# Softmax sums of an attention stage: replicated by TensorE, spread by DMA, added by GpSimd alone

### What does this kernel compute?

```python
cp = leaky_relu(einsum('btd,cd->btc', representations, Wc) + bc)
q, k, v = ...                          # (B, T, 16, 8), (B, T, 16, 8), (B, T, 16, 64)
scores = einsum('bqhd,bkhd->bhqk', q, k) / SCALE
attn = softmax(scores, axis=-1)        # over 512 keys, no mask
out = einsum('bhqk,bkhd->bqhd', attn, v).reshape(B, T, 1024)
proj = leaky_relu(einsum('btv,dv->btd', out, Wo) + bo)
return representations + proj
```

### What does the change do?

The sums become products of 32 columns of `half_ones` (ones in 16 of them, zeros in 16) as weights, with the probabilities streaming past: query tile t goes to column tile t of TensorE, so that partitions 32t to 32t+15 of PSUM hold the sums of head 0 and the next 16 those of head 1. For pairs 0 to 6 of a row the three additions are made by GpSimd, and eight such products follow; the inverses (128x128 now) are copied by eight DMAs from one partition each to the 64 rows of a head in SBUF (`inv_rows`), and VectorE multiplies from there. The last pair has no additions: 32 products accumulate the four chunks in bank 0, and its spread stays on TensorE. Some waits name other semaphores accordingly.

```diff
+            def sum_rows(k, src, start, stop):
+                for e in range(2):
+                    for t in range(QT):
+                        last = T.matmul(PSUM[t * LANE:(t + 1) * LANE, k, 0:P], half_ones[:, 16 - 16 * e:48 - 16 * e],
+                                        src(e)[:, t * P:(t + 1) * P], start=start and e == 0, stop=stop and e == 1)
+                return last
+
             def sums(s):
-                pe.wait_ge(m_acc, b * PAIRS + s + 1)
-                pe.wait_ge(m_rows, a.stacks(b, min(s + 3, PAIRS)))
-                if s:
-                    pe.wait_ge(m_norm, b * PAIRS + s)
-                for t in range(QT):
-                    for e in range(2):
-                        at = e * SEQ + t * P
-                        last = T.matmul(PSUM[:, 7, 2 * t + e:2 * t + e + 1], acc01[s % 2][:, at:at + P], ones_col[:, :],
-                                        start=True, stop=True)
+                if s == PAIRS - 1:
+                    for c in range(QT):
+                        last = sum_rows(0, lambda e: a.probsT(s, c)[:, e, :], c == 0, c == QT - 1)
+                else:
+                    pe.wait_ge(m_acc, b * (PAIRS - 1) + s + 1)
+                    pe.wait_ge(m_rows, a.stacks(b, min(s + 3, PAIRS)))
+                    if s:
+                        pe.wait_ge(m_inv, b * PAIRS + s)
+                    last = sum_rows(7, lambda e: acc[s % 2][:, e * SEQ:(e + 1) * SEQ], True, True)
                 last.then_inc(m_sums, 1)
...
             def spread(s):
                 pe.wait_ge(m_inv, b * PAIRS + s + 1)
-                pe.wait_ge(m_rows, a.stacks(b, min(s + 4, PAIRS)))
                 for t in range(QT):
                     for e in range(2):
+                        at = t * LANE + 16 * e
                         last = T.matmul(PSUM[e * VD:(e + 1) * VD, 7, t * P:(t + 1) * P],
-                                        inv[:, 2 * t + e:2 * t + e + 1].to_broadcast([P, VD]), ident[:, :], start=True, stop=True)
+                                        ident[:, at:at + 1].to_broadcast([P, VD]), inverses, start=True, stop=True)
...
                 value(s, 1)
-                if s >= 2:
-                    spread(s - 2)
                 scores_T(s, 3)
...
             value(PAIRS - 1, 3)
-            spread(PAIRS - 2)
+            pe.wait_ge(m_max, a.tiles(b, a.units * PAIRS))
+            sums(PAIRS - 1)
             finish(0, 6)
-            sums(PAIRS - 1)
-            finish(6, 1)
             spread(PAIRS - 1)
-            finish(7, 1)
+            finish(6, 2)
...
             def invert(s):
                 dve.wait_ge(m_sums, b * PAIRS + s + 1)
-                Vv.reciprocal(inv, PSUM[:, 7, 0:2 * QT]).then_inc(m_inv, 1)
+                k = 0 if s == PAIRS - 1 else 7
+                Vv.reciprocal(inverses, PSUM[:, k, 0:P]).then_inc(m_inv, 1)
 
             def normalise(s):
                 dve.wait_ge(m_outs, a.groups(b, s + 1))
-                dve.wait_ge(m_spread, b * PAIRS + s + 1)
-                Vv.tensor_tensor(OT[:, s, :], OT[:, s, :], bank(7), ALU.mult).then_inc(m_norm, 1)
+                if s == PAIRS - 1:
+                    dve.wait_ge(m_spread, b + 1)
+                    factors = bank(7)
+                else:
+                    dve.wait_ge(m_replica, 8 * 16 * (b * (PAIRS - 1) + s + 1))
+                    factors = inv_rows
+                Vv.tensor_tensor(OT[:, s, :], OT[:, s, :], factors, ALU.mult).then_inc(m_norm, 1)
...
             for s in range(PAIRS):
                 ahead = 4 * s + 7
-                tile(ahead)
-                if s:
-                    add23(s - 1)
-                tile(ahead + 1)
-                tile(ahead + 2)
+                for i in range(a.units):
+                    tile(ahead + i)
                 if s >= 2:
                     normalise(s - 2)
-                tile(ahead + 3)
                 if s:
                     invert(s - 1)
-            add23(PAIRS - 1)
...
-            for s in range(PAIRS):
+            for s in range(PAIRS - 1):
                 pool.wait_ge(m_exp, a.tiles(b, 4 * s + 2))
                 if s >= 2:
                     pool.wait_ge(m_sums, b * PAIRS + s - 1)
-                g.tensor_tensor(acc01[s % 2].rearrange("p (e q) -> p e q", e=2), a.probsT(s, 0), a.probsT(s, 1), ALU.add)\
-                    .then_inc(m_acc01, 1)
-                pool.drain()
-                pool.wait_ge(m_acc23, b * PAIRS + s + 1)
-                g.tensor_tensor(acc01[s % 2], acc01[s % 2], acc23, ALU.add).then_inc(m_acc, 1)
+                total = acc[s % 2].rearrange("p (e q) -> p e q", e=2)
+                g.tensor_tensor(total, a.probsT(s, 0), a.probsT(s, 1), ALU.add).then_inc(m_acc01, 1)
+                for c in (2, 3):
+                    pool.wait_ge(m_exp, a.tiles(b, 4 * s + c + 1))
+                    pool.drain()
+                    last = g.tensor_tensor(total, total, a.probsT(s, c), ALU.add)
+                last.then_inc(m_acc, 1)
...
+                for s in range(PAIRS - 1):
+                    sp.wait_ge(m_inv, b * PAIRS + s + 1)
+                    if s:
+                        sp.wait_ge(m_norm, b * PAIRS + s)
+                    for e in range(2):
+                        for t in range(QT):
+                            at = t * LANE + 16 * e
+                            row = inverses[at:at + 1, :]
+                            load(inv_rows[e * VD:(e + 1) * VD, t * P:(t + 1) * P],
+                                 bass.AP(row.tensor, row.offset, [[2 * XK, 1], [0, VD], [1, P]]), m_replica)
```

More of the change, by code:

```diff
@@ L125, in decoder_kernel @@
         ones_col = sb("ones_col", [P, 1])
+        half_ones = sb("half_ones", [P, 48])
         tri_turn = sb("tri_turn", [P, 4 * PAIRS])
@@ L270, in decoder_kernel @@
         s_xi, s_xsp, s_xn = (sem("x1_" + n) for n in ("sums_inverted", "spread", "values_normalised"))
-        (m_parts, m_picked, m_stacked, m_scores, m_max, m_split, m_turned, m_rows, m_scoresT, m_exp, m_acc01, m_acc23,
+        (m_parts, m_picked, m_stacked, m_scores, m_max, m_split, m_turned, m_rows, m_scoresT, m_exp, m_acc01, m_replica,
          m_acc, m_sums, m_inv, m_spread, m_norm, m_values, m_outs) = (sem("m_" + w) for w in (
             "parts", "picked", "stacked", "scores", "max", "max_split", "max_turned", "max_rows", "scores_T",
-            "exp", "sum01", "sum23", "sum0123", "sums", "inverted", "spread", "normalised", "values", "values_copied"))
+            "exp", "sum01", "replicated", "sum0123", "sums", "inverted", "spread", "normalised", "values", "values_copied"))
         m_tri = sem("m_triangle_cleared")
@@ L545, in paired_scalar @@
                         if i < 3:
-                            act.wait_ge(m_acc, b * PAIRS + s - 1)
+                            act.wait_ge(m_acc, b * (PAIRS - 1) + s - 1)
                         else:
-                            act.wait_ge(m_acc01, b * PAIRS + s)
+                            act.wait_ge(m_acc01, b * (PAIRS - 1) + s)
                     probs, at = a.unit_probsT(s, i), a.scoresT_bank(k)
@@ L593, in tile @@
                         split_maxima(n // a.units)
-            def add23(s):
-                dve.wait_ge(m_exp, a.tiles(b, 4 * s + 4))
-                if s:
-                    dve.wait_ge(m_acc, b * PAIRS + s)
-                Vv.tensor_tensor(acc23.rearrange("p (e q) -> p e q", e=2), a.probsT(s, 2), a.probsT(s, 3), ALU.add)\
-                    .then_inc(m_acc23, 1)
             n = {"v": iter(range(8)), "t": iter(range(7))}
@@ L672, in decoder_kernel @@
         FT = Kraw
-        acc01 = [QXA[:, 0:1024], PB[:, :, :].rearrange("p r n -> p (r n)")[:, 0:1024]]
+        acc = [QXA[:, 0:1024], QXA[:, 1024:2048]]
         PBX = [PB[:, 0, :], PB[:, 1, :], VA[:, 2560:2560 + XK]]
-        acc23 = QXA[:, 1024:2048]
         inv = rinv[:, :, :].rearrange("p a b -> p (a b)")
+        inverses = PB[:, 0, 0:P]
+        inv_rows = YT[:, :]
         KM8 = KMA[:, :].rearrange("p (h k) -> p h k", h=8)
@@ L801, in _ @@
             g.memset(ones_col[:, :], 1.0)
+            g.memset(half_ones[:, :], 0.0)
             g.memset(maxparts[:, :, :, :].bitcast(F32), 0.0)
@@ L806, in _ @@
             g.memset(half_mask[0:64, 0:1], 1.0)
+            g.memset(half_ones[:, 16:32], 1.0)
             pool.drain()
```

### What did one profiled run look like?

The page is one execution under the profiler, slowest core; times in us unless marked ns, Lnnn a source line. Parts: engine busy times, 40 slices in busy tenths (PEclk is TensorE's granted clock), DMA queues, the critical chain, the costliest instruction groups (busy, mean ns, idle before and its releaser), DMA issues.

```text
span 2181.3 us, 26879 instructions
## 1 busy us (share of the span) xinstructions
PE 1858.5 (85%) x10313; PEld 1084.1 (50%) x10313; DVE 1042.2 (48%) x2106; ACT 889.4 (41%) x1422; POOL 467.3 (21%) x555
## 2 busy tenths in 40 slices
PE   3698898977988888879898897898988978989788
PEld 2354644634454555544555564345554743555556
DVE  5575475544643353456333534463335255533442
ACT  2222222223535453345353633452635425535343
POOL 2475375300330021004300300042003001500020
PEclk8799999978999999989999998799999988999999
DMA  7000000000000000000000000000000000000000
GB/s 195 1 1 0 0 0 0 1 0 1 0 2 0 1 1 1 6 0 1 1 1 1 1 1 5 0 1 1 1 1 1 1 6 0 1 1 1 1 1 6
DMA packets 18259, 13.26 MB, mean 6 GB/s; under 512 B 7643, under 2 KB 14783, under 8 KB 18143
## 3 DMA queue, kind: packets, MB, share of 16 engines
q1 hardware_dynamic: 17951, 11.65, 2.0%
q10 hardware_dynamic: 192, 0.02, 0.0%
HBM read 10.55 MB, written 1.05 MB: 5 GB/s over the span
## 4 chain that ended last, share of the span: by engine, by line
PE 65%; issue 10%; DVE 8%; ACT 6%; POOL 5%; POOLq 5%; DVEq 1%; DMA 0%; SPq 0%; ACTq 0%
PE PSUM L1252 6%; PE PSUM L1418 5%; PE PSUM L1410 5%; PE PSUM L1296 5%; PE PSUM L421 4%; PE PSUM L1320 3%; PE PSUM L377 3%; PE PSUM L434 3%; POOLq L860 2%; PE PSUM L1383 2%; PE PSUM L1306 2%; POOLq L858 2%; POOL OTA L862 2%; POOL OTA L857 2%; PE PSUM L399 2%
## 5 line engine op out<-in xcount | busy, mean ns | idle before, releaser
L568 DVE TENSOR_REDUCE negmax<-PSUM 128x2 f32<-128x1024 f32 (+3 forms) x256 | 257.7, 1021 | 111.2 <-PE PSUM L383 62.9
L550 ACT ACTIVATE PTA<-PSUM 128x1024 f32<-128x1024 f32 (+1 forms) x224 | 214.1, 963 | 127.7 <-PE PSUM L421 124.2
L233 POOL TENSOR_TENSOR rstd<-var,neg_half 128x4 f32<-128x4 f32 (+1 forms) x33 | 33.5, 1016 | 974.0 <-DVE var L223 920.5
L2004 DVE TENSOR_REDUCE nmax<-PSUM 128x1 f32<-128x589 f32 x128 | 98.8, 772 | 176.9 <-PE PSUM L1297 176.9
L1252 PE MATMUL PSUM<-PTA,VA 128*64 128x512 f32 x512 | 145.7, 647 | 4.7 <-ACT OTA L529 2.2
L1665 ACT ACTIVATE PTA<-PSUM,V 128x512 f32<-128x512 f32 x128 | 87.9, 687 | 132.5 <-PE PSUM L1410 129.6
L1296 PE MATMUL PSUM<-KMA,QXA 128*128 128x512 f32 x256 | 136.4, 615 | 5.7 <-ACT VA L1624 3.1
L421 PE MATMUL PSUM<-QSTACK,KSTACK 64*128 64x512 f32 (+3 forms) x512 | 111.2, 454 | 21.8 <-ACT PTA L550 7.5
L1410 PE MATMUL PSUM<-YT,W 128*128 128x512 f32 x256 | 123.4, 630 | 0.0
L1418 PEld LDWEIGHTS PSUM<-W,PTA 128*128 128x128 f32 x1024 | 118.2, 192 | 10.0 <-issue 9.9
L1418 PE MATMUL PSUM<-W,PTA 128*128 128x128 f32 x1024 | 119.7, 275 | 0.0
(11 more groups left out here) (412 smaller groups left out, 3777.7 us busy)
## 6 DMA issues: line engine op xcount, KB each, us to landing
W<-in_L_ffn_W_dram SPq DMA_DIRECT2D x1, 2048.0 KB
out_dram<-X SPq DMA_DIRECT2D x4, 256.0 KB, 2.3
PTA<-in_L_attn_Wc_dram SPq DMA_DIRECT2D x1, 640.0 KB
PTA<-in_L_attn_Wo_dram SPq DMA_DIRECT2D x1, 512.0 KB
Wkv<-in_L_xattn_Wkv_dram SPq DMA_DIRECT2D x1, 512.0 KB
KMA<-in_L_attn_ttt_proj_dram SPq DMA_DIRECT2D x1, 256.0 KB
QXA<-in_L_ffn_w_up_dram SPq DMA_DIRECT2D x1, 256.0 KB
QXA<-in_L_ffn_w_down_dram SPq DMA_DIRECT2D x1, 256.0 KB
```

Source lines behind the costliest of these rows:

```text
L550: A.activation(probs, PSUM[:, at:at + 2, 0:probs.shape[2]], ACT.Exp).then_inc(m_exp, 1)
L568: last = Vv.tensor_reduce(negmax[:, s % 2, t, :], PSUM[:, k:k + 2, at:at + a.width(t)], AX.X, ALU.max, negate=True)
L2004: Vv.tensor_reduce(nmax[:, 0, i % 3:i % 3 + 1], PSF[:, at:at + XK], AX.X, ALU.max, negate=True).then_inc(s_max, 1)
```

### How fast was the old version?

| | |
|---|---|
| time, median of three | 2181.55 us |
| profiled execution, its own time | 2182.99 us |
| span in the profile | 2181.3 us |
| granted TensorE clock, mean | 0.919 |
| TensorE busy (matmul) | 1858.5 us, 85% |
| VectorE busy | 1042.2 us, 48% |
| ScalarE busy | 889.4 us, 41% |
| GpSimd busy | 467.3 us, 21% |

### Faster or slower?

The kernel now needs 2.0% more time.

The changed kernel took 2230.24 us (median of ten runs, 2217.64 to 2236.38), against 2181.92 us for the kernel before in ten runs. The ratio is 1.0203, with a 95% interval of 1.0171 to 1.0235: slower, by about 2%.

What follows compares the result with a forecast made beforehand. The prediction took TensorE to bound the unmasked layer-1 self attention. From 2181.92 us, 31 to 36 us saved over 28 pairs and 4 us at row ends gave 2143 us, range 2130 to 2165; faster 0.91, slower 0.06.

Steps and rivals of the forecast that it cites:

- 31 to 36 us saved by the sums: TensorE, full passes: 1.95 us of one-column products goes, four-tile products of 0.6 to 1.0 us come; net 1.1 to 1.3 us, 28 times.
- about 4 us at the end of rows: Last pair gains its spread slot (0.6 us), tail loses one spread and gains longer sums: about 1 us per row.
- the eight copies have nearly a whole period to land: Row copies between inverse and multiplication: expected to land in time, as one store of 256 KB lands in 2.3 us.
- the strongest way to slower: Row copies take more than a period, VectorE waits, maxima come late, 28 pairs grow by 1 us: 2210 us; slower 0.06.
- VectorE has room: The multiplication from SBUF beside a busy GpSimd may stretch, 1.77 us against 0.69 us, but VectorE can absorb it.
- the prediction's 0.1 us: Removing the 1.04 us spread from TensorE returns only about this, since TensorE would still wait for ScalarE's exponential.
- GpSimd's third addition: GpSimd goes from two to three additions of 2.36 us, 7.1 us in a period of about 9 us; VectorE loses 1.2 us.

### Why was the prediction wrong?

The prediction was 2143 us, from 31 to 36 us saved by the sums, about 4 us at the end of rows, and nothing paid for the copies. The kernel came out at 2230.24 us.

**The main cause is the eight row copies per pair.** With one copy in place of eight and all else as changed, the kernel took 2146.33 us: 84 us less, and 36 us less than before the change. The copies close a ring on VectorE: inverse, eight copies, multiplication by the copied rows, next inverse. SyncE issues the copies one behind the other, about 0.6 us each, and the last lands 3.3 us after its own issue began, so from the start of an inverse to the multiplication that waits for its copies it is 8.74 us (646.04 to 654.78 us), and one round of the ring is about 9.4 us. The rest of a pass needs 8.77 us. One copy took 3.74 us for the same way, four took 6.17 us, and with either the passes stayed at 8.78 us; eight copies of an eighth of the size took 7.43 us, and the passes stayed too. So it is a threshold: under the pass the copies are free in the full passes, and over it the multiplication comes late.

**What lateness sets off.** With the eight copies kept and the GpSimd additions cut to 8 of 1024 columns, the kernel took 2203.75 us: 26.5 us of the loss need the additions as well. The rows of the changed kernel show how, in the first batch row. Late by 0.64 us, the multiplication began at 582.81 us, 0.01 us after the second of two GpSimd additions in a row, and ended 0.56 us after it, 2.92 us for 0.69 us. So the maxima, which VectorE casts and splits for TensorE to turn, came late, TensorE idled for 2.44 us, and where its granted clock had been 1.00, it was 0.50, the lower of its two levels (2.4 and 1.2 GHz), from 588 to 594 us. In the next pass the multiplication met an addition again (2.53 us), and the cast of the maxima met the one after: it began at 599.54 us and ended at 601.57 us, and the addition ended at 601.54 us. TensorE idled for another 2.44 us, and passes took up to 13.6 us. In three of these passes the multiplication no longer waited for copies, so there the copies were not the bound any more; the meetings with the additions and the half clock were what the rows show, and what kept them going was not tested apart. The Trainium skill, "SBUF — State Buffer", section "SBUF: two separate sides", calls the port pair of VectorE and GpSimd "an exclusive lock, not a bandwidth split" for a VectorE operation with two SBUF inputs, or in a 2-port mode, against a GpSimd operation; the trace agrees for the multiplication, since with its factors in PSUM it took 0.69 us beside the same additions. The cast has one SBUF input and waited as well; whether it ran in a 2-port mode no run here shows.

**Where the time lies.** The profiles can be split in two: the stretch from the first sums of a batch row to the addition of the output bias, the four rows together, and the rest of the span. The rest is for the most part code that no edit touches.

| kernel | this stretch, us | rest of the span, us |
|---|---|---|
| before the change | 299.5 | 1881.8 |
| before, with the new sums alone | 260.4 | 1886.6 |
| with the whole change | 340.9 | 1892.2 |
| the same with one copy per pair | 251.1 | 1894.0 |
| with four copies per pair | 252.7 | 1907.2 |
| with eight copies of an eighth of the size | 268.1 | 1905.7 |
| with eight copies and small GpSimd additions | 296.2 | 1911.4 |
| with no copies and the spread on TensorE | 264.7 | 1900.7 |

The cost of seven of the eight copies, 89.8 us, lies in the stretch alone, and 44.7 us of it go with the additions. But that run paid 19 us more in the rest, so that its gain of 26.5 us understates the collisions. The column on the right moves by up to 30 us between kernels, and the cause of that stayed open.

**The step that failed** was "the eight copies have nearly a whole period to land; one store of 256 KB lands in 2.3 us". It took the bytes for the measure. Seven issues in a row and then 3.3 us from the start of the eighth to its landing fill 7.7 us before the inverse and the multiplication are counted, and a pass that the same change makes shorter had 8.77 us for all of it. The scenario named as the strongest way to slower was this one, at 1 us per pair and 2210 us, with a chance of 0.06; its first steps and its direction were right. Its size was too small: it left out the collisions, the clock and the end of a row.

**"VectorE has room" failed too.** This was the reason given for expecting no loss from a multiplication that is stretched beside GpSimd. Busy time says there is room (48% before). But each of these instructions stands between two maxima, in order, and what came late was the next split that TensorE waits for.

**The end of a row** was forecast as a gain of a microsecond per batch row. Against the kernel with one copy it lost 6 to 8 us in each of the four rows instead (17.0 us from the last sums to the addition of the output bias in the first, for 10.6 us), because there the copies of pair 6, the inverse of pair 7 and its spread follow one another with little beside them; TensorE waits 4.86 us.

**What was right.** The four-tile sums took 0.65 us for 1.95 us; alone in the old kernel they made the pass 8.92 us for 10.22 us and the kernel 2148.64 us, 33 us less, within the 31 to 36 us forecast for the sums; that so close a match holds for the whole kernel is part luck, since 39.1 us were gained in the stretch and 4.8 us lost in the rest. The spread, 1.04 us long, was worth 0.14 us per full pass (8.92 against 8.78 us), as the prediction's 0.1 us said: with the spread gone, TensorE waits 0.65 us for ScalarE's exponential there. GpSimd's third addition cost no full pass any time as long as nothing came late: with the spread on TensorE the pass was 8.93 us with all three on GpSimd and 8.92 us with one on VectorE. In the last passes and the end of a row the spread had less cover: there the kernel with one copy was 2.8 us per batch row ahead of the one with the spread on TensorE. So of the three parts, the sums were most of the gain, the move off TensorE was worth 13.6 us in the stretch as long as one copy stood in its place (264.7 less 251.1 us), and the price of the other seven copies was larger than both together.

About 7 us per batch row remain that no part of the change explains directly: the same untouched stage, 140 us after the attention, ran at 0.66 of the clock in some rows and at 1.00 in others. It is where the kernels with one and with four copies differ by 15 us, though their attention passes are equal, and its trigger was not found.

### What carries over to other kernels?

Count a transfer inside a loop by its whole ring: issues times their number, landing, and the instructions on both sides, and set it against the pass as it will be after the change, not as it is. Before moving work off the busiest engine, look whether the next instruction there waits for another engine anyway; if it does, the move buys nearly nothing in that place, and any latency that it adds can only cost. Where the engine that becomes late shares SBUF with one that runs long instructions, a small lateness can turn into the length of one of those, and the lateness of one pass can outlast its first cause.

### What did the runs show of the hardware?

- A copy from one partition to 64 rows of SBUF holds the SyncE queue 0.60 us (0.46 us for the first), and a copy to 8 rows 0.62 us; single issues took up to 1.77 us. From the start of the last issue to the landing it was 3.3 us for eight copies of 32 KB, the same for four, and 1.7 us for eight of 4 KB. The Trainium skill, "Perfetto Trace Analysis", section "DMA Instruction — HWDGE (DVE, Sync)", says that the reported window of such an instruction leaves out the movement of data; the trace agrees, as the last of eight issues ended at 579.98 us and the landing was at 582.72 us, 2.7 us later.
- A VectorE multiplication of 128x512 with both inputs in SBUF took 2.92 us when it began 0.01 us after a GpSimd addition of 128x1024, and 0.69 us with one input in PSUM beside the same additions.
- A VectorE cast of 8 elements per partition, 0.18 us by itself, took up to 2.28 us beside a GpSimd addition of 128x1024; three of them (2.03, 2.15 and 2.22 us) ended within 0.04 us of its end.
- VectorE's reciprocal of 128x128 from PSUM took 0.95 us, and that of 128x8 took 0.21 us.
- Eight f32 products (16 records) took 1.95 us with one column streaming past weights of 128x128, 1.04 us with 128 columns on two column tiles, and 0.64 us with 128 columns on four.
- After TensorE had idled for 2.44 us in the changed kernel, its granted clock was 0.50 for 6 us, where it had been 1.00 (the windows 580 to 586 us and 588 to 594 us).
